# Eight-core attention and MoE layer: expert 0's first weights issued behind the scatters, shared blocks in the projection's last steps, expert 0's transposes among the shared blocks

### Which function is being tuned?

```python
def layer(x):                                   # x: 8 x 2048 x 1024, float32
    x = x + attention(layernorm(x)) @ Wr + br   # 16 heads of 64
    h = layernorm(x)
    p, idx = top_k(softmax(h @ router_w + router_b), 2)     # 8 experts
    shared = gelu(h @ sw1 + sb1) @ sw2 + sb2                # 1024 -> 2048 -> 1024
    e_i = gelu(h @ rw1[i] + rb1[i]) @ rw2[i] + rb2[i]       # for the two experts i of a token
    return x + shared + sum(p_i * e_i)
```

### What does the change do?

1. GpSimd: the pieces of expert 0's first matrix (WA2) no longer go out after projection steps 1 to 8; one goes out behind each pair of the first 16 scatters, which begin at projection step 13.
2. GpSimd: the second 16 scatters wait for shared block t-2, before for t+3. Then, new, GpSimd waits for the load of XTILE's first four tiles before it issues expert 0's second matrix (WB1).
3. TensorE: shared blocks 0, 1 and 2 stand in steps 16, 17 and 18 of the projection loop, ahead of those steps' transposes and logits.
4. TensorE and ScalarE: expert 0's transposes and their evacuations stand behind shared blocks 28 to 31; the router's exponentials stand behind block 20's Gelu.
5. Three small constants are loaded by SyncE behind its second load of x, before by ScalarE.

```diff
--- before.py
+++ after.py
@@ -335,6 +335,10 @@
 
         def run_sync(e):
             for t in range(NMT):
+                if t == 2:
+                    e.dma_start(out=EPS[:], in_=c_eps).then_inc(eps_in, 16)
+                    e.dma_start(out=IDB[:], in_=c_idb).then_inc(idb_in, 16)
+                    e.dma_start(out=ONES[:], in_=c_ones).then_inc(ones_in, 16)
                 if t >= 4:
                     e.wait_ge(xb_done, t - 3)
                 e.dma_start(out=ring(XT, t % 4), in_=xtok[t * 128:(t + 1) * 128, :]).then_inc(xt_in[t % 4], 16)
@@ -507,31 +511,31 @@
                         e.dma_start(out=BRR[:], in_=br_row).then_inc(brr_in, 16)
                         e.dma_start(out=RWW[:], in_=rww_rl).then_inc(rww_in, 16)
 
-            e.wait_ge(av_mm, len(SCORES))
-            for i in range(PIECES):
-                e.wait_ge(op_mm, i + 1)
-                piece(WA2, w1cat[1], i, w1_in[0])
-
 
             def scatter(k, t):
                 e.indirect_dma_start(xe, bass.IndirectOffsetOnAxis(IDX[:, k * NMT + t:k * NMT + t + 1], 0),
                                      xn2(t), None).then_inc(scat, 16)
 
+            e.wait_ge(av_mm, len(SCORES))
             e.wait_ge(zero_out, 16 * 3 * NE)
             e.wait_ge(rt, RT_IDX)
-            for t in range(HALF):
-                for k in range(2):
-                    n = 2 * t + k
-                    if n < 6:
-                        e.wait_ge(op_mm, 14 + n // 2)
-                    else:
-                        e.wait_ge(s_mm1, n - 5)
-                    scatter(k, t)
+            for n in range(2 * HALF):
+                if n < 8:
+                    e.wait_ge(op_mm, 13 + n // 2)
+                elif n < 11:
+                    e.wait_ge(lg_mm, 6 + n)
+                else:
+                    e.wait_ge(s_mm1, n - 10)
+                scatter(n % 2, n // 2)
+                if n % 2 == 1:
+                    piece(WA2, w1cat[1], n // 2, w1_in[0])
             e.wait_ge(rt, RT_HALF + RT_IDX)
             for t in range(HALF, NMT):
-                e.wait_ge(s_mm1, t + 3)
+                e.wait_ge(s_mm1, t - 2)
                 for k in range(2):
                     scatter(k, t)
+
+            e.wait_ge(xe_in[0], 16)
 
             e.wait_ge(op_mm, NMT)
             load(WB1, w2cat[1], w2_in[0])
@@ -700,7 +704,28 @@
                                      stop=(i == NMT - 1), skip_group_check=True)
                 m.then_inc(pos_mm, 1)
 
+            def shared_first(n):
+                k, ht = n // 16, n % 16
+                W = WA1 if k < AHEAD else WA2
+                if n == 0:
+                    e.wait_ge(s1_in, W_IN)
+                    e.wait_ge(x1_done, NMT - 1)
+                elif n < 4:
+                    e.wait_ge(x1_done, NMT)
+                elif ht == 0 and k == AHEAD:
+                    e.wait_ge(e_gelu, 16 * NE)
+                else:
+                    e.wait_ge(s_gelu, n - 3)
+                psv = PM1[:, (n % 4) * 512:(n % 4 + 1) * 512]
+                for kc in range(NCH):
+                    m = e.matmul(psv, W[:, kc * DFF + ht * 128:kc * DFF + (ht + 1) * 128],
+                                 xln2t(kc, 4 * k, 512), start=(kc == 0), stop=(kc == NCH - 1))
+                m.then_inc(s_mm1, 1)
+
             for i in range(NMT + 3):
+
+                if i >= NMT:
+                    shared_first(i - NMT)
                 if i < NMT:
                     t = i
                     if t >= 2:
@@ -738,25 +763,6 @@
                                      start=(c == 0), stop=(c == NCH - 1))
                     m.then_inc(lg_mm, 1)
 
-            def shared_first(k):
-                W = WA1 if k < AHEAD else WA2
-                for ht in range(16):
-                    n = 16 * k + ht
-                    if n == 0:
-                        e.wait_ge(x1_done, NMT)
-                        e.wait_ge(s1_in, W_IN)
-                    elif ht == 0 and k == AHEAD:
-                        e.wait_ge(e_gelu, 16 * NE)
-                    elif n >= 4:
-                        e.wait_ge(s_gelu, n - 3)
-                    psv = PM1[:, (n % 4) * 512:(n % 4 + 1) * 512]
-                    for kc in range(NCH):
-                        m = e.matmul(psv, W[:, kc * DFF + ht * 128:kc * DFF + (ht + 1) * 128],
-                                     xln2t(kc, 4 * k, 512), start=(kc == 0), stop=(kc == NCH - 1))
-                    m.then_inc(s_mm1, 1)
-                    if n == 4:
-                        positions(1)
-
             def shared_second(k):
                 if k < AHEAD:
                     e.wait_ge(h1_in[k], 16)
@@ -788,12 +794,15 @@
                 m.then_inc(tr_mm, 1)
 
 
-            shared_first(0)
-            shared_first(1)
+            for n in range(3, 16 * AHEAD):
+                shared_first(n)
+                if n == 4:
+                    positions(1)
+                if n >= 28:
+                    transposes(0, n - 28)
+            transposes(0, 4)
             e.wait_ge(rt, RT_END)
             steps = e.value_load(QI[0:1, 0:1])
-            for q in range(5):
-                transposes(0, q)
             for x in range(NE):
                 e.wait_ge(tr_ev, NMT + 5 * (x + 1))
                 e.wait_ge(w1_in[x % 2], W_IN * (x // 2 + 1))
@@ -865,10 +874,12 @@
                 e.reg_add(i, i, 1)
 
             e.wait_ge(w1_in[0], W_IN * 5)
-            shared_first(2)
+            for n in range(32, 48):
+                shared_first(n)
             e.wait_ge(w2_in[0], W_IN * 5)
             shared_second(0)
-            shared_first(3)
+            for n in range(48, 64):
+                shared_first(n)
             for k in range(1, 4):
                 shared_second(k)
 
@@ -1149,9 +1160,6 @@
 
 
         def run_scalar(e):
-            e.dma_start(out=EPS[:], in_=c_eps).then_inc(eps_in, 16)
-            e.dma_start(out=IDB[:], in_=c_idb).then_inc(idb_in, 16)
-            e.dma_start(out=ONES[:], in_=c_ones).then_inc(ones_in, 16)
             e.wait_ge(eps_in, 16)
 
             def evacuate(t):
@@ -1206,40 +1214,41 @@
             evacuate2(NMT - 2)
             evacuate2(NMT - 1)
 
-            def shared_gelu(k):
+            def shared_gelu(n):
+                k, ht = n // 16, n % 16
                 to = WB2[:, k * 8192:(k + 1) * 8192] if k < AHEAD else hidden(k)
-                if k == 1:
+                if n == 16:
 
                     for j in range(4):
                         e.wait_ge(x1_out[j], 16 * 4)
-                for ht in range(16):
-                    n = 16 * k + ht
-                    if k == 3 and ht == 0:
-
-                        for j in range(3):
-                            e.wait_ge(y_out[j], Y_ALL[j])
-                    e.wait_ge(s_mm1, n + 1)
-                    e.activation(to[:, ht * 512:(ht + 1) * 512],
-                                 PM1[:, (n % 4) * 512:(n % 4 + 1) * 512], AF.Gelu,
-                                 bias=B1ALL[:, ht:ht + 1]).then_inc(s_gelu, 1)
-
-            def evacuate_rows(x):
-                for q in range(5):
-                    n = NMT + 5 * x + q
-                    e.wait_ge(tr_mm, n + 1)
-                    e.activation(XET.ap().rearrange("p (c q) -> p c q", c=NCH)[:, :, q * 128:q * 128 + QS[q]],
-                                 chunks(TR[:, (n % 2) * 1024:(n % 2 + 1) * 1024])[:, :, 0:QS[q]],
-                                 AF.Copy).then_inc(tr_ev, 1)
+                elif n == 48:
+
+                    for j in range(3):
+                        e.wait_ge(y_out[j], Y_ALL[j])
+                e.wait_ge(s_mm1, n + 1)
+                e.activation(to[:, ht * 512:(ht + 1) * 512],
+                             PM1[:, (n % 4) * 512:(n % 4 + 1) * 512], AF.Gelu,
+                             bias=B1ALL[:, ht:ht + 1]).then_inc(s_gelu, 1)
+
+            def evacuate_rows(x, q):
+                n = NMT + 5 * x + q
+                e.wait_ge(tr_mm, n + 1)
+                e.activation(XET.ap().rearrange("p (c q) -> p c q", c=NCH)[:, :, q * 128:q * 128 + QS[q]],
+                             chunks(TR[:, (n % 2) * 1024:(n % 2 + 1) * 1024])[:, :, 0:QS[q]],
+                             AF.Copy).then_inc(tr_ev, 1)
 
             e.wait_ge(b1_in, 16)
-            for k in range(AHEAD):
-                shared_gelu(k)
-
-            e.wait_ge(rt, RT_END)
-            e.activation(EX[:], EX[:], AF.Exp).then_inc(ex_done, 1)
-            e.activation(E2[:], E2[:], AF.Exp).then_inc(ex_done, 1)
+            for n in range(16 * AHEAD):
+                shared_gelu(n)
+                if n == 20:
+
+                    e.wait_ge(rt, RT_END)
+                    e.activation(EX[:], EX[:], AF.Exp).then_inc(ex_done, 1)
+                    e.activation(E2[:], E2[:], AF.Exp).then_inc(ex_done, 1)
+                if n >= 28:
+                    evacuate_rows(0, n - 28)
+            evacuate_rows(0, 4)
             steps = e.value_load(QI[0:1, 0:1])
-            evacuate_rows(0)
             for x in range(NE):
```

(7 more changed lines are left out.)

### What did one profiled run look like?

One profiled execution on the slowest core, in us unless ns is written; L12 is line 12 of the kernel. 1 busy time (PEld: TensorE's weight loads), 2 busy tenths in 40 slices (PEclk: granted clock), 3 DMA queues, 4 the chain that ended last, 5 costly groups with the idle time before them and its releaser, 6 DMA issues.

```text
span 1247.8 us, 21053 instructions; the slowest of 8 cores (1241.8 to 1247.8 us)
## 1 busy us (share of the span) xinstructions
PE 1144.0 (92%) x7648; PEld 595.6 (48%) x7648; DVE 447.0 (36%) x617; ACT 505.8 (41%) x671; POOL 224.8 (18%) x389
## 2 busy tenths in 40 slices
PE   5978888888888898949999999999999999999998
PEld 3533333333333344437574747575756565344443
DVE  5456668776655572000101010101010111143476
ACT  4768898888881224333131313132222221112100
POOL 1022223222220013521010111111111110212230
PEclk9999999999998998969999999999999999999999
DMA  6769665674859953999999999987869994585484
GB/s 191 244 186 202 152 162 87 186 161 109 136 83 224 245 210 123 245 212 194 195 194 265 261 193 185 191 251 134 268 122 197 191 194 95 168 282 183 154 308 162
DMA packets 66212, 235.34 MB, mean 189 GB/s; under 512 B 8256, under 2 KB 9152, under 8 KB 64576
## 3 DMA queue, kind: packets, MB, share of 16 engines
q0 software_dynamic: 34592, 123.87, 51.7%
q1 hardware_dynamic: 31088, 110.04, 25.8%
q10 hardware_dynamic: 432, 0.07, 0.0%
HBM read 241.40 MB, written 74.45 MB: 253 GB/s over the span
## 4 chain that ended last, share of the span: by engine, by line
PE 75%; DVE 7%; DMA 7%; issue 5%; ACT 4%; POOL 0%; DVEq 0%; SPq 0%; ACTq 0%; POOLq 0%
PE PM L810 20%; PE PM L825 18%; PE PM L774 9%; PE PM L754 7%; PE SLOT L647 4%; PE NUM L665 3%; PE DEN L672 3%; ACT PT L1187 3%; DMA x1d<-XT 3%; DVE RC L931 3%; PE PM L832 2%; DMA XTILE<-xe 2%; DVE DS L922 2%; DMA XT<-xtok 2%; PE PV L606 1%
## 5 line engine op out<-in xcount | busy, mean ns | idle before, releaser
L1187 ACT ACTIVATE PT<-SLOT 128x1024 bf16<-128x1024 f32 (+1 forms) x320 | 262.5, 903 | 44.1 <-PE SLOT L647 43.0
L810 PE MATMUL PM<-XET,WA 128*128 128x288 bf16 x2048 | 253.9, 287 | 1.4 <-ACT XET L1230 1.1
L825 PE MATMUL PM<-WB,HE_T 128*128 128x512 bf16 x1024 | 228.1, 379 | 0.0
L810 PEld LDWEIGHTS PM<-XET,WA 128*128 128x128 bf16 x2048 | 200.3, 98 | 55.5 <-issue 4.6
L1108 DVE TENSOR_TENSOR YST<-PM,B2BC 128x512 f32<-128x512 f32 x64 | 44.3, 692 | 458.9 <-PE PM L825 458.9
L1247 ACT ACTIVATE HE_T<-PM,B1ALL 128x576 bf16<-128x576 f32 x128 | 94.8, 741 | 254.1 <-PE PM L810 254.1
L825 PEld LDWEIGHTS PM<-WB,HE_T 128*128 128x128 bf16 x1024 | 98.5, 98 | 111.4
L665 PE MATMUL NUM<-PT,VX 128*64 128x512 bf16 (+3 forms) x640 | 114.9, 358 | 18.4 <-DVE NS L919 15.3
L754 PE MATMUL PM<-XLN2T,WA 128*128 128x512 bf16 x512 | 115.5, 389 | 2.6 <-issue 2.6
L647 PE MATMUL SLOT<-QT,KT 64*128 64x512 bf16 (+3 forms) x640 | 100.4, 353 | 18.0 <-ACT PT L1187 14.1
L672 PE MATMUL DEN<-PT,ONES 128*64 128x512 bf16 (+3 forms) x640 | 109.9, 348 | 5.9 <-DVE DS L922 5.9
(11 more groups left out here) (114 smaller groups left out, 891.1 us busy)
## 6 DMA issues: line engine op xcount, KB each, us to landing
WA<-w1cat POOLq DMA_DIRECT2D x80, 512.0 KB, 22.0
WB<-w2cat POOLq DMA_DIRECT2D x40, 512.0 KB, 24.3
XT<-xtok SPq DMA_DIRECT2D x32, 512.0 KB, 5.4
WA<-w2cat POOLq DMA_DIRECT2D x32, 512.0 KB, 13.9
wbf<-WA SPq DMA_DIRECT2D x8, 2048.0 KB, 7.8
yd<-YST SPq DMA_DIRECT2D x32, 512.0 KB, 9.5
WB<-wbf POOLq DMA_DIRECT2D x32, 512.0 KB, 20.8
xe<-ZERO SPq DMA_DIRECT2D x16, 512.0 KB, 5.5
```

The lines of the kernel that those rows point to most:

```text
L810: m = e.matmul(psv, w_first(x)[:, kc * DFF + ht * 128:kc * DFF + (ht + 1) * 128], XET[:, at:at + CAP // 2], start=(kc == 0), stop=(kc == N ...
L825: m = e.matmul(PM2[:, b:b + 512], HE_T[:, at:at + 128], W[:, kc * D + (i % 2) * 512:kc * D + (i % 2 + 1) * 512], start=(kc == 0), stop=(kc ...
L1187: e.activation(heads(pt(n), lo, 512), heads(slot(r), lo, 512), AF.Exp, scale=0.125).then_inc(expd, 1)
```

### What were the times without the change?

| what | value |
|---|---|
| time, median of 3 runs (lowest, highest) | 1260.68 us (1257.32, 1280.44) |
| profiled execution: its own time, its span | 1249.36 us, 1247.8 us |
| spans of the 8 cores | 1241.8 to 1247.8 us |
| TensorE matmul busy | 1144.0 us (92%) |
| VectorE / ScalarE / GpSimd busy | 447.0 / 505.8 / 224.8 us |
| moved by DMA | 235.34 MB, mean 189 GB/s |

### What was expected?

Experts and kernel end were taken as TensorE-bound and untouched; the change acts at about 376 to 587 us. Gains of 8, 4, 18 and 2 us make 32, less 7 for new waits: net 25, 1235 us, range 1223 to 1249.

### Did it help?

New time over old: 0.9854, so faster.

| | before | after |
|---|---|---|
| time, median of 4 runs | 1259.0 us | 1239.95 us |
| lowest run | 1255.55 us | 1239.53 us |
| profiled execution: its own time, its span | 1249.36, 1247.8 us | 1239.53, 1238.0 us |

The ratio of the times is 0.9854, 95% interval 0.9824 to 0.9884. That is faster by 18.4 us of 1259.0 (14.6 to 22.2), and it lies within 2%. One of the four runs of each kernel (1280.44 and 1372.5 us) fell in a slower state that both kernels show; the ratio leaves it out, and without it the medians are 1257.32 and 1239.85 us.

A forecast was written before the change was run, and what follows sets the result against it.

The forecast's parts named there:

- the part around XTILE, its clock and its new waits: Before expert 0: 18 us back from idle time and transposes, 2 us from the clock, against 7 us for new waits.
- new waits: Cost of 7 us: expert 0's second or expert 1's first matrix may be waited for, and block 28 stands for XTILE.
- The gaps at the projection's end: End of the projection: small TensorE gaps, one of 1.62 us, fill with shared blocks, giving 4 us.
- The projection without the pieces' traffic: Projection: x1's stores free x's ring sooner without the pieces, giving 8 us, estimated from one step and the next.
- The wait for XTILE and the transposes: Before expert 0: with WB1 held back, the 14.87 us idle and 3 us of transposes are taken back, 18 us.
- The clock: Around XTILE's wait before expert 0: a TensorE clock that no longer drops gives 2 us.
- WB1 coming late for expert 0: Expert 0: WB1 still issued at about 515 us but needed some 30 us earlier, so possibly waited for; within the 7 us.
- The strongest way to the other side: Scatters queue behind pieces, XTILE and WB1 come late, expert 0 waits over 30 us: 1266 us; slower by over 2%: 0.05.

### Why was the prediction right, and where its terms were wrong?

**The outcome.** The kernel became faster by 18.4 us (ratio 0.9854), and 1235 us was forecast with a range of 1223 to 1249; 1239.95 us lies in it. The gain forecast was 25 us. The main cause of the measured gain on the slowest core, as far as two traces show it, is that the projection stage ends earlier, since the eight transfers of expert 0's first matrix (the pieces) no longer share it: 13.7 of the 17.6 us by which expert 0 starts earlier. On three other cores of its die the projection gives little more than half (10.1 of 18.3 us, 8.2 of 15.9, 9.3 of 16.3), and the shorter waits for XTILE, the tile of expert 0's rows, another 4.5 to 6.5 us. This is a comparison of the two traces on all eight cores. No kernel with one part of the change undone was run, so the split between the parts rests on what each stretch contains, and on no measured undoing.

That the total came within 5 us is in part luck. The projection gave 5.7 us more than forecast, which made up for more than half of the 9 us by which the part around XTILE, its clock and its new waits fell short (forecast 18 and 2 less 7, found 3.4 and 0.6). The gaps at the projection's end fell short by another 3.4.

**The projection without the pieces' traffic: forecast 8 us, found 13.7 us** (8.2 to 13.6 on the other seven cores, by the last large matmul). The mechanism was right. With eight loads of 512 KB gone from the stretch, the DMA share from 370 to 450 us fell from 0.89 to 0.65, the stores of x1 landed in 3.6 us where they took 7.2, and TensorE was busy 77.8 of 80 us where it was busy 69.0. The forecast took its 8 us from the step ahead of the sixth piece (11.2 us) and the one behind it, and for these two it was right: the sixth and seventh steps took 11.2 and 7.5 us where they now take 4.95 each, 8.8 us less in all. (It said that the neighbours of the long step took 4 to 5 us; the one behind it took 7.5.) What it left out is the ninth step, behind the last piece, with 9.1 us in place of 4.95, and 0.9 us in the eleventh.

**The gaps at the projection's end filled by three shared blocks: forecast 4 us, found 0.6 us.** From the projection's end to the end of shared block 27 it took 59.5 us before and 58.9 after. TensorE's waits there added up to 5.1 us before and to 3.6 after: one of 2.38 us for the evacuation of a transpose is still there, and one of 1.19 us for the prefix sums is new. The clock costs as much as it did. Before, the first five blocks took 10.6 us where five at full clock take 8.6; after, 24 blocks took 43.3 us where they take 41.5, with a granted clock of 0.91 from 480 to 500 us where it had been 1.00.

**The wait for XTILE and the transposes: forecast 18 us, less 7 us for new waits, found 3.4 us.** This is the step that failed. The forecast read that XTILE's load is slow because the load of WB1, expert 0's second matrix, shares the engines with it, and that holds so far as the traces go: with WB1 held back, the load took 5.2 to 6.1 us in place of 21 to 22. The Trainium skill, in "DMA: Bandwidth & Descriptors", section "Queues, rings and completion order", says that each DMA engine takes turns between the queues that have work for it; the 21 us of a SyncE load beside GpSimd's, and 6 us without them, agree with that. What the forecast did not see is that two other times took the place of the one that went:

- The last scatter landed 18.5 us after its issue, before 10.0 us. The stretch from 450 to 500 us, which had a DMA share of 0.28 to 0.52 and looked free for the pieces, ran at 1.03 with them, and the scatters shared it. That the pieces are what made the scatters land late is not shown, since no run parts the two. XTILE came 5.42 us late for the transpose behind shared block 28 on the slowest core, 2.2 to 2.6 us late on the other three of its die, and in time on cores 0 to 3, whose shared blocks ended later.
- The tile of the last 64 rows may be loaded only after shared block 31, since it lies over what that block reads. Its load took 8.2 us beside those of WB1 and of expert 1's first matrix, and TensorE stood still for 8.09 us. Before, the same load was hidden behind the wait for the first four tiles. The forecast named XTILE as one transfer, and it is two with different conditions.

Together TensorE waited 13.5 us for XTILE, after 14.9 before. The other 2 us of the 3.4 came from the transposes, four of which now run among the shared blocks.

**The clock: forecast 2 us, found 0.6 us.** It still drops: it was 0.87, 0.72 and 0.64 in the three stretches from 510 to 536 us, in which TensorE waited 13.5 us. Expert 0's first matrix took 32.7 us, before 33.3.

**WB1 coming late for expert 0: feared, and it did not happen.** It was issued at 517.5 us and needed at 569; TensorE waited for no weights in any expert. The strongest way to the other side, a stop of over 30 us for WB1, had its first links (scatters behind the pieces, XTILE late) but not its last.

**What is open.** The profiled executions are 9.8 us apart and the timed runs 18.4 us. The difference lies behind the experts. On core 6 the last stage began 18.2 us earlier, but it took 168.5 us before and 176.6 after, with the same instructions, and on all of cores 4 to 7 it took 174.6 to 176.6 us after, against 165.9 to 167.6 on cores 0 to 3. The granted clock from 1080 to 1200 us on cores 0, 3, 4 and 6 after (same columns as above):

```profile
1080.00:1200.00 120.00, 120.00 (x558) 54.41 (x556) 63.91 (x63) 13.74 (x20) 31.08 (x24) 1.00 0.68 222
...
1080.00:1200.00 120.00, 120.00 (x558) 54.41 (x556) 59.08 (x57) 17.67 (x26) 28.21 (x21) 1.00 0.70 230
...
1080.00:1200.00 120.00, 119.31 (x516) 52.91 (x526) 59.29 (x57) 13.74 (x20) 28.94 (x22) 0.94 0.64 208
...
1080.00:1200.00 120.00, 120.00 (x528) 53.03 (x527) 57.62 (x56) 14.64 (x22) 26.51 (x21) 0.94 0.64 209
```

It is 1.00 on the first die and 0.94 on the second, in one stage, in one execution; before it was 0.99 to 1.00 on all eight cores. The 0.94 is a mean. In shorter stretches of the same stage, on core 6, the clock is either 1.00 or 0.81:

| us, core 6 after | granted clock | DMA share |
|---|---|---|
| 1069-1076 | 0.81 | 1.01 |
| 1076.5-1083 | 1.00 | 0.97 |
| 1084-1089 | 0.81 | 1.00 |
| 1090-1106 | 1.00 | 0.64 |
| 1107-1112 | 0.81 | 0.88 |
| 1113-1120 | 1.00 | 0.84 |
| 1121-1125 | 0.81 | 0.92 |
| 1127-1160 | 1.00 | 0.15 |
| 1161-1166 | 0.81 | 0.94 |

Three more stretches at 0.81 follow, up to 1214 us, which makes eight, of 5 to 7.5 us each and about 50 us in all. At 0.81 of the clock 50 us lose some 9.5 us, an estimate from these rows. In the kernel before, core 6 has one such stretch, around 1090 us, of 5 us. It loses 0.9 us by the same reckoning, and the difference of 8.6 us covers the 8.1 us by which the stage became longer. What sets the stretches off is not shown: in the profile after, none falls in the 33 us with a DMA share of 0.15, but the cores of the other die have none at all with a share as high.

So in the profiled pair the slowest core gave 8 us back. The other two runs of the kernel after that took about 1240 us look the same, with a mean clock of 0.980 to 0.985 on cores 4 to 7 and of 0.986 to 0.993 on cores 0 to 3. The profiled execution of before is also 6 us faster than the fastest of its timed runs (1249.36 against 1255.55). If the timed runs of before lost the same 8 us at their end, they would stand at about 1257 us, where they do stand, and the gain would be the 17.6 us of expert 0's start. That fits and was not shown, since those runs left no trace. Open too is what each part gives by itself, above all whether the transposes' place costs time.

### What carries over to other kernels?

A transfer that is moved out of a full stretch gives back what it cost there in every step, so the loss is to be read from all steps of the stretch and not from the worst one alone (here the ninth step was left out, with 4.2 us); and the stretch that it moves to loses its room. Before a wait is counted as gone, list every load that the waiting work needs, with the event that allows its issue: when the first comes early, the one that is allowed last sets the time. A hold that clears the way for a small urgent load also leaves the DMA engines idle (0.49 and 0.66 here). Here it covered the first of two urgent loads, and TensorE then waited for the second.

### What the traces showed of the hardware that was not expected

One die lowered its clock in the last stage and the other did not: a mean of 0.94 on cores 4 to 7 and 1.00 on cores 0 to 3, with TensorE busy all of 120 us on nearly every core of both. It did so in stretches at 0.81: from 1069 to 1074 us cores 5, 6 and 7 all stand at 0.81 and core 0 at 1.00. The 0.91 from 480 to 500 us on core 6 is of the same kind, with 0.82 from 480 to 485 us and 0.81 from 494.5 to 499. The Trainium skill, in "TensorE: Matmul & The Clock Gate", section "Seeing it yourself", tells of a limiter that takes a whole die to 13/16 of the clock (0.81) once three of its cores run dense matmuls, and holds it while the load lasts. The level, and that it acts on a die, agree with these rows. That it holds does not: it came and went eight times in 150 us with TensorE never idle, the first die did not slow in that stage, and in the experts' stage before it all eight cores ran at 1.00 from 560 to 1050 us, with TensorE busy for 488 us or more of the 490.

On cores 0 to 3 ScalarE stopped in the middle of the shared blocks for something that the profile shows no semaphore of, and TensorE behind it. ScalarE and TensorE of core 2 after:

```profile
490.64 2.42 ACT L1229 ACTIVATE WB<-PM,B1ALL 128x512 bf16<-128x512 f32 x4 [11.65 <-remote]
```
```profile
491.47 26.72 PE L721 MATMUL PM<-XLN2T,WA 128*128 128x512 bf16 x110 [7.93 <-ACT WB L1229]
```

TensorE lost 7.93 us there, 5.4 us on core 0, 7.1 us on core 1 and 10.8 us on core 3, which is also the core that gained only 7.6 us. On core 2 GpSimd stopped too, for 5.6 us, in the same stretch. Before, such stops cost cores 0 to 3 between 3.2 and 3.8 us, and cores 4 to 7 have none in either kernel. They fall where the DMA share is 0.9 to 1.03, and they grew when more transfers were put there. Their cause was not found.
